# Moving v's evictions and a cast from VectorE to ScalarE, taking epsilon into a logarithm's bias, and placing the side work anew

## The diff under test

The two evictions per block that bring v from PSUM to SBUF go from VectorE to ScalarE. So does the cast of the first FFN's rest to bfloat16. VectorE no longer adds epsilon to the variance in an instruction of its own: ScalarE's logarithm gets it as its bias, from a column that GpSimd fills once, and the later step that multiplied by variance + epsilon adds it in the same instruction. The exponential that makes the first guess of 1 / sqrt now writes to another tile. Nearly all rows of the table of places change; some of them are shown, `-` the old and `+` the new.

```diff
-        r0 = mv[:, :, :, 1]
-        nq, rstd = lnv, ve
+        nq, r0, rstd = lnv, ve, ve
+        epsc = sb("epsc", [P, 1])
...
-        ln_stat = [signal(f"ln_stat{n}", 2 * NT + 1) for n in range(5)]
+        ln_stat = [signal(f"ln_stat{n}", 2 * NT) for n in range(5)]
...
-        row("p_in", 1, 0, PE=[6.2, 11, 12, 20.2], ACT=[6, 12, 12.1, 21])
+        row("p_in", 1, 0, PE=[6.2, 13.2, 14, 18.1], ACT=[5, 12.2, 14, 17.2])
-        row("q_stat", None, -1, ACT=[43.2], DVE=[24, 24.1, 40])
+        row("q_stat", None, -1, ACT=[33.1], DVE=[10, 22, 22.1])
-        row("q_norm", None, -1, ACT=[52], DVE=[46])
+        row("q_norm", None, -1, ACT=[52], DVE=[36])
-        row("p_rows", 1, 0, SP=[28])
+        row("p_rows", 1, 0, SP=[49])
-        row("l_Z", 1, 0, SP=[67])
+        row("l_Z", 1, 0, SP=[51])
-        row("l_O", 0, 0, SP=[52])
+        row("l_O", 0, 0, SP=[68])
-        row("f_rest", None, 1, DVE=[62, 62.1, 62.2, 62.4])
+        row("f_rest", None, 1, ACT=[62], DVE=[61.1, 61.2, 62])
-        row("l_U", 0, 1, SP=[88])
+        row("l_U", 0, 1, SP=[94])
-        row("p_in", 0, 1, PE=[94.1, 95, 100.2, 101], ACT=[98, 99, 102.1, 105])
+        row("p_in", 0, 1, PE=[92, 96, 98, 101], ACT=[97, 98.1, 100, 102])
-        row("a_q", None, 2, PE=[119, 127], ACT=[121, 126])
-        row("a_v", None, 2, PE=[119.1, 126.1], DVE=[122, 127])
+        row("a_v", None, 2, PE=[118.1, 126], ACT=[119, 126])
+        row("a_q", None, 2, PE=[120, 124.2], ACT=[120, 123])
-        row("a_k", None, 2, PE=[123, 126], ACT=[123, 124])
+        row("a_k", None, 2, PE=[124, 125], ACT=[120.1, 125])
...
+            pool.memset(epsc[:, :], EPS).then_inc(eps_set.sem, 1)
...
             def root(b, n, k):
                 if k:
                     return
-                act.wait_ge(*ln_stat[n].by(b, 2 * NT + 1))
-                act.activation(lnv[:, n, :], ve[:, n, :], ACT.Ln).then_inc(ln_root[n].sem, 1)
+                act.wait_ge(*ln_stat[n].by(b, 2 * NT))
+                act.activation(lnv[:, n, :], mv[:, n, :, 1], ACT.Ln, bias=epsc[:, 0:1]).then_inc(ln_root[n].sem, 1)
                 act.wait_ge(*ln_root[n].by(b, 1))
                 act.activation(r0[:, n], lnv[:, n, :], ACT.Exp, scale=-0.5).then_inc(ln_root[n].sem, 1)
...
+            def attn_v(b, _, p):
+                act.wait_ge(*a_v_ps.by(b, p + 1))
+                act.copy(vx[:, 2 * p:2 * p + 2, :, 0:HD],
+                         bank("a_v", None, p).rearrange("p (i h d) -> p i h d", i=2, h=HEADS)).then_inc(a_vc.sem, 1)
...
+            def ffn_rest(b, _, k):
+                act.wait_ge(*f_rest.by(b, KD))
+                act.copy(xparts[:, 1, :, :], xrest).then_inc(f_lo.sem, 1)
...
                     dve.bn_aggr(mv[:, n, i, :], stats[:, n, i, :]).then_inc(st.sem, 1)
-                dve.wait_ge(*st.by(b, 2 * NT))
-                dve.tensor_scalar(ve[:, n, :], mv[:, n, :, 1], EPS, None, ALU.add).then_inc(st.sem, 1)
...
-                dve.tensor_tensor(nq[:, n, :], nq[:, n, :], ve[:, n, :], ALU.mult).then_inc(o.sem, 1)
+                dve.scalar_tensor_tensor(nq[:, n, :], mv[:, n, :, 1], EPS, nq[:, n, :], ALU.add, ALU.mult).then_inc(o.sem, 1)
...
-            def attn_v(b, _, p):
-                dve.wait_ge(*a_v_ps.by(b, p + 1))
-                dve.tensor_copy(vx[:, 2 * p:2 * p + 2, :, 0:HD],
-                                bank("a_v", None, p).rearrange("p (i h d) -> p i h d", i=2, h=HEADS)).then_inc(a_vc.sem, 1)
...
-                elif k == KD:
-                    dve.wait_ge(*f_rest.by(b, KD))
-                    dve.tensor_copy(xparts[:, 1, :, :], xrest).then_inc(f_lo.sem, 1)
```

More of the change, by code:

```diff
@@ L214, in block_kernel @@
         zero_set = signal("zero_set")
+        eps_set = signal("eps_set")
         cast_done = signal("cast_done")
@@ L303, in block_kernel @@
         row("a_score", None, 1,
-            PE=[1, 1.1, 2, 3, 3.1, 5, 6.3, 8.2, 10, 10.1, 10.4, 10.5, 14, 14.1, 15.1, 16, 18, 18.1, 20, 20.1, 21, 23, 25, 25.1, 27, 28, 30.2, 31.1, 33, 33.1, 34, 35, 35.1, 37, 38, 38.1, 40.2, 40.3, 42, 42.1, 44, 44.1, 45.1, 46, 48, 48.1, 49, 49.1],
-            ACT=[0, 0.1, 1, 2.1, 3, 3.1, 7, 7.1, 9, 9.1, 11, 11.1, 15, 15.1, 16, 17, 18, 18.1, 19, 20, 22, 22.1, 22.2, 22.3, 25.1, 26, 31, 31.1, 32, 32.1, 33, 33.1, 35, 35.1, 38.1, 38.2, 42, 42.1, 43, 43.1, 44, 44.1, 47, 47.1, 48, 48.1, 49, 49.1])
@@ L306, in block_kernel @@
-        row("d_gate1", 1, -1, PE=[6, 6.1], ACT=[1.1, 2], DVE=[5, 6])
-        row("p_in", 1, 0, PE=[6.2, 11, 12, 20.2], ACT=[6, 12, 12.1, 21])
[L308 to L317, removed]
-        row("q_stat", None, -1, ACT=[43.2], DVE=[24, 24.1, 40])
-        row("p_silu", 1, 0, ACT=[25])
-        row("p_x", 1, 0, PE=[30, 30.3], ACT=[28])
-        row("p_rows", 1, 0, SP=[28])
@@ L332, in block_kernel @@
-        row("p_sp", 1, 0, ACT=[58])
[L333 to L336, removed]
-        row("f_rest", None, 1, DVE=[62, 62.1, 62.2, 62.4])
-        row("f_gate", None, 1, PE=[65, 65.1, 65.2, 68, 68.1, 68.2], ACT=[63, 64, 64.1, 66, 66.1, 67])
-        row("f_silu", None, 1, ACT=[64.2, 68])
-        row("f_up", None, 1, PE=[65.3, 68.3, 68.4, 69, 70.1, 74], DVE=[66, 68, 68.1, 70, 72, 75])
@@ L357, in block_kernel @@
-        row("m_norm3", None, 1, ACT=[93.1], DVE=[94])
-        row("q_htail", None, -1, POOL=[94, 99, 100, 100.1, 102, 107, 113, 113.1, 115, 116, 116.1, 118])
-        row("p_in", 0, 1, PE=[94.1, 95, 100.2, 101], ACT=[98, 99, 102.1, 105])
-        row("q_hquant", None, -1,
-            DVE=[95, 95.1, 96, 96.1, 96.2, 96.3, 100.3, 101.2, 101.3, 101.4, 101.5, 101.6, 112, 113, 113.1, 113.2, 113.3, 113.4, 115, 116, 117, 118, 118.1, 118.2])
-        row("q_hturn", None, -1, PE=[98, 100, 107, 113.1, 118, 118.1, 121, 121.1], ACT=[101.1, 102, 112, 113.1, 117.1, 118, 122, 122.1])
@@ L363, in block_kernel @@
[L363 to L371, removed]
@@ L372, in block_kernel @@
-        row("p_silu", 0, 1, ACT=[106])
[L373 to L380, removed]
-        row("a_q", None, 2, PE=[119, 127], ACT=[121, 126])
@@ L382, in block_kernel @@
-        row("a_v", None, 2, PE=[119.1, 126.1], DVE=[122, 127])
-        row("l_O", 1, 0, SP=[122])
-        row("store", None, -1, SP=[122.1])
-        row("a_k", None, 2, PE=[123, 126], ACT=[123, 124])
+            PE=[1, 1.1, 1.2, 3, 3.1, 5, 7.1, 9, 10, 11, 13, 13.1, 16.1, 16.2, 17, 18, 19, 20, 22, 22.1, 23, 23.1, 24, 25, 27.1, 28.1, 29.2, 29.3, 30.2, 30.3, 31, 32, 33, 34, 34.3, 34.4, 39.1, 39.2, 41, 41.1, 43, 43.1, 45, 46, 47, 47.1, 49, 49.1],
+            ACT=[0, 0.1, 1, 2.1, 3, 3.1, 9, 9.1, 10, 10.1, 12, 12.1, 15, 16, 17, 17.1, 18, 19, 19.1, 20, 20.1, 20.2, 22, 22.1, 24, 25, 27, 28, 30, 31, 31.1, 32, 33, 33.2, 35.1, 35.2, 42.1, 42.2, 43, 43.1, 44, 44.1, 47, 47.1, 48, 48.1, 50, 50.1])
@@ new lines, in block_kernel @@
+        row("d_gate1", 1, -1, PE=[6, 6.1], ACT=[1.1, 2], DVE=[4, 4.1])
+        row("p_du1", 0, 0, POOL=[2])
+        row("p_in", 1, 0, PE=[6.2, 13.2, 14, 18.1], ACT=[5, 12.2, 14, 17.2])
+        row("d_out", 1, -1, PE=[6.3, 6.4, 7, 8], DVE=[8, 10.1])
+        row("p_conv", 1, 0, DVE=[7, 7.1, 7.2, 14, 14.1, 15, 15.1, 15.2, 15.3, 19, 19.1, 19.2])
+        row("a_mask", None, 1, POOL=[7, 12, 14, 14.1, 19, 20, 22, 22.1, 36, 37, 37.1, 39, 51, 51.1, 51.2, 51.3])
+        row("q_stat", None, -1, ACT=[33.1], DVE=[10, 22, 22.1])
@@ new lines, in block_kernel @@
+        row("a_qmask", None, 1, ACT=[13, 14.1, 25.1, 26])
+        row("l_X", 1, 0, SP=[14])
+        row("a_weigh", None, 1, PE=[14.1, 28, 39, 51])
+        row("a_sums", None, 1, PE=[16, 29, 46.1, 52], ACT=[14.2, 23, 42, 53], DVE=[16, 26, 50, 55])
+        row("l_Z", 0, 0, SP=[19])
+        row("p_silu", 1, 0, ACT=[22.2])
+        row("z_in", 0, 0, PE=[27, 29.1, 34.1, 34.2], ACT=[22.3, 26.1, 33.3, 35])
+        row("p_x", 1, 0, PE=[30, 30.1], ACT=[29])
+        row("d_gate0", 0, 0, PE=[37.1, 37.3], ACT=[36, 36.1], DVE=[40, 40.1])
@@ new lines, in block_kernel @@
+        row("q_norm", None, -1, ACT=[52], DVE=[36])
+        row("p_dt", 1, 0, PE=[37, 37.2, 44, 50], ACT=[37, 41, 46, 53.1])
+        row("z_silu", 0, 0, ACT=[38])
+        row("p_rows", 1, 0, SP=[49])
+        row("l_Z", 1, 0, SP=[51])
+        row("a_onturn", None, 1, PE=[53, 53.1], ACT=[55, 55.1])
+        row("l_g0", None, 1, SP=[54])
+        row("a_wo", None, 1, PE=[55, 57], DVE=[58, 59])
+        row("l_d0", None, 1, SP=[55])
+        row("q_quant", None, -1, DVE=[57, 59.4, 60, 61, 62.1, 69], POOL=[68, 76, 80])
@@ new lines, in block_kernel @@
+        row("p_sp", 1, 0, ACT=[58])
+        row("f_stat", None, 1, ACT=[58.1], DVE=[59.1, 59.2, 59.3])
+        row("f_turn", None, 1, PE=[59, 59.1], ACT=[61, 61.1])
+        row("f_norm", None, 1, ACT=[59], DVE=[59.5])
+        row("p_du0", 1, 0, POOL=[59])
+        row("f_rest", None, 1, ACT=[62], DVE=[61.1, 61.2, 62])
+        row("f_gate", None, 1, PE=[65, 65.1, 65.2, 67, 67.1, 67.2], ACT=[63, 63.1, 64, 66, 66.1, 67])
+        row("p_du1", 1, 0, POOL=[63])
+        row("f_silu", None, 1, ACT=[64.1, 69])
@@ new lines, in block_kernel @@
```

(52 more changed lines are left out.)

## What the kernel has to compute

```python
x = x + attention(layernorm(x))          # 16 heads of 16; chunked linear attention with squared scores
x = x + ffn_int8(layernorm(x))           # 768 hidden, silu(gate) * up, integer weights / 127
n = layernorm(x) * norm_g + norm_b       # inside the third step, around a layernorm of x as well
x = x + mamba_f(n) + flip(mamba_b(flip(n)))
x = x + ffn_fp4(layernorm(x))            # 704 hidden, block-wise FP4 quantisation of inputs and weights

def mamba(x):                            # 512 inner channels, 16 states, 512 steps
    u = silu(conv4(x @ Win_u)); z = x @ Win_z
    dt = softplus(low_rank(u) @ Wdt + bdt)
    h[t] = exp(dt[t] * A) * h[t-1] + (dt[t] * u[t]) * B[t]
    y = sum_n(h * C) + u * D
    return (y * silu(z)) @ Wout

def layernorm(x):
    return (x - mean(x)) * rsqrt(var(x) + 1e-5)
```

## Where the time went without the edit

| measure | value |
|---|---|
| median of 3 runs | 4967.09 us (4966.69 to 4967.93) |
| profiled execution, its own time | 4973.48 us |
| its span | 4971.8 us |
| VectorE (DVE) busy | 4489.6 us, 90% |
| TensorE (PE) busy | 4114.2 us, 83% |
| GpSimd (POOL) busy | 4066.5 us, 82% |
| ScalarE (ACT) busy | 3372.3 us, 68% |
| DMA | 710.98 MB, mean 143 GB/s |

### Profiler output for the unedited kernel

How to read it: one execution, slowest core, us unless ns; L and a number is a source line. 1 busy time by engine, 2 the same in 40 slices (tenths; PEclk the granted TensorE clock), 3 DMA queues, 4 the chain that set the end, 5 groups by cost and what they waited for, 6 DMA issues and landing times.

```text
span 4971.8 us, 68461 instructions
## 1 busy us (share of the span) xinstructions
PE 4114.2 (83%) x22237; PEld 2765.8 (56%) x22284; DVE 4489.6 (90%) x6148; ACT 3372.3 (68%) x5519; POOL 4066.5 (82%) x1994
## 2 busy tenths in 40 slices
PE   6787889888888888889788888988889788888766
PEld 3355555555555556555555555555555555556554
DVE  5489998999999999998999999999998999999895
ACT  4576767667676667767667676766767667776553
POOL 1387979888898888889888897888889888898894
PEclk8898999999999999999999999999999999999888
DMA  4244434444444444444444444444444444444441
GB/s 133 95 158 151 152 129 160 148 136 153 137 157 151 140 150 143 155 139 153 153 137 146 144 156 138 152 147 140 147 141 156 144 141 161 139 155 135 146 151 52
DMA packets 374324, 710.98 MB, mean 143 GB/s; under 512 B 45446, under 2 KB 82886, under 8 KB 371622
## 3 DMA queue, kind: packets, MB, share of 16 engines
q1 hardware_dynamic: 373974, 706.60, 43.7%
HBM read 688.55 MB, written 17.89 MB: 142 GB/s over the span
## 4 chain that ended last, share of the span: by engine, by line
DVE 48%; ACT 17%; issue 17%; PE 11%; POOL 5%; DMA 1%; DVEq 0%; SPq 0%; ACTq 0%; POOLq 0%
DVE psum L1293 14%; DVE arena_m L1301 11%; DVE arena_m L1293 8%; ACT psum L1037 5%; DVE arena_m L1260 3%; POOL arena_m L810 3%; ACT L861 2%; PE psum L1445 2%; ACT arena_a L911 1%; PE psum L1508 1%; DVE arena_a L1088 1%; PE psum L1371 1%; PE psum L1404 1%; PE psum L1480 1%; DVE stats L1133 1%
## 5 line engine op out<-in xcount | busy, mean ns | idle before, releaser
L810 POOL TENSOR_TENSOR arena_m<-arena_m 128x1024 f32<-128x1024 f32 x1024 | 2437.5, 2398 | 114.5 <-PE psum L1579 73.7
L1037 ACT ACTIVATE psum<-arena_m,Aneg 128x512 f32<-128x512 f32 x2048 | 1385.7, 691 | 788.6 <-DVE arena_m L1301 754.8
L1293 DVE TENSOR_TENSOR_SCAN psum<-psum,arena_m 128x512 f32<-128x512 f32 x1280 | 1541.6, 1217 | 165.6 <-ACT psum L1037 145.6
L1579 PEld LDWEIGHTS psum<-ident,arena_m 128*128 128x128 f32 x8192 | 999.8, 148 | 418.1 <-issue 286.3
L1579 PE MATMUL psum<-ident,arena_m 128*128 128x128 f32 x8192 | 1191.3, 286 | 41.7 <-POOL arena_m L817 34.0
L817 POOL TENSOR_TENSOR arena_m<-arena_m 128x1024 f32<-128x1024 f32 x384 | 914.4, 2381 | 327.9 <-DVE arena_m L1293 327.2
L1293 DVE TENSOR_TENSOR_SCAN arena_m<-psum,arena_m 128x512 f32<-128x512 f32 x768 | 931.5, 1213 | 49.2 <-ACT psum L1037 46.4
L1301 DVE TENSOR_TENSOR arena_m<-psum,arena_m 128x512 f32<-128x512 f32 x1280 | 859.3, 671 | 0.0
L1404 PE MATMUL psum<-arena_a 64*128 64x512 f32 (+3 forms) x2048 | 386.0, 472 | 111.1 <-ACT arena_a L911 62.5
L911 ACT ACTIVATE arena_a<-psum 128x512 f32<-128x512 f32 (+3 forms) x1024 | 381.9, 438 | 123.7 <-PE psum L1404 114.1
L1480 PE MATMUL psum<-wB,arena_a 128*128 128x352 f32 x1024 | 361.5, 481 | 40.3 <-ACT arena_a L961 16.1
(11 more groups left out here) (142 smaller groups left out, 6063.9 us busy)
## 6 DMA issues: line engine op xcount, KB each, us to landing
arena_m<-brow SPq DMA_DIRECT2D x2048, 256.0 KB, 3.7
wB<-kept_B SPq DMA_DIRECT2D x16, 1408.0 KB, 6.7
wU<-kept_U SPq DMA_DIRECT2D x32, 512.0 KB, 4.2
wU<-kept_Z SPq DMA_DIRECT2D x32, 512.0 KB, 4.5
wO<-kept_O SPq DMA_DIRECT2D x32, 512.0 KB, 5.1
wA<-kept_A SPq DMA_DIRECT2D x16, 768.0 KB, 5.7
wB<-kept_B SPq DMA_DIRECT2D x16, 768.0 KB, 4.4
wA<-kept_A SPq DMA_DIRECT2D x16, 640.0 KB, 4.8
```

Of the source, the lines that this page charges most:

```text
L810: pool.tensor_tensor(hb[s % HBS], bS[s % RBS].unsqueeze(1).to_broadcast([P, 2, T]), du[:, two, :], ALU.mult).then_inc(m_dbu.sem, 1)
L1037: act.activation(EB[j % EBS], dt[r][:, m, :], ACT.Exp, scale=Aneg[:, r, m, n:n + 1]).then_inc(m_dA.sem, 1)
L1293: dve.tensor_tensor_scan(v if by_pool(s) else EB[j % EBS], EB[j % EBS], v, 0.0, ALU.mult, ALU.add).then_inc(m_scan.sem, 1)
L1579: ins = pe.matmul(y[:, i * P:(i + 1) * P], hb[s % HBS][:, m % 2, i * P:(i + 1) * P], ident[:, :], start=False, stop=(n == NS - 1 and i == ...
```

## Expected

The prediction took VectorE to bound the kernel where the change acts. From 4967 us it subtracted 73 us of VectorE work and added 10 us of scan waits, giving 4904 us, with a range of 4868 to 4948 us.

## On the chip

The kernel now needs 1.8% less time.

The changed kernel takes 4879.49 us (median of 4 runs, 4876.99 to 4880.15), the kernel before 4967.51 us beside it (4966.69 to 4975.24): 88 us less, a ratio of 0.9818 with a 95% interval of 0.9801 to 0.9835. The profiled execution took 4880.15 us.

What follows compares the result with a forecast made beforehand.

Steps and rivals of the forecast that it cites:

- VectorE's own stream is the path: On VectorE's in-order stream of scans, products and side work, removing a microsecond of side work shortens the span by nearly as much.
- 73 us less of VectorE's busy time: VectorE loses v's evictions (21.7 us), the cast (36.0) and epsilon's addition (20.0), 77.7 us, less 4.6 us given back.
- 4.6 us for the longer form of a norm step: In the rstd step, a tensor_tensor becomes a scalar_tensor_tensor; at 561 against 504 ns, 80 executions give back 4.6 us.
- ScalarE takes 38 us and has room: ScalarE takes 32 evictions and 16 casts, an estimated 38 us; it already waits 788.6 us before the decay exponentials.
- 10 us of it come back as scan waits: About a quarter of ScalarE's added 38 us makes exponentials late and returns as 10 us of VectorE scan waits.
- The new places count as zero: The other pieces' new places in the table count as zero, with a wide margin, as they can remove or make waits.
- The other side of the forecast: New places make exponentials late so often that VectorE's 145.6 us of scan waits double, giving 5040 us; chance of slower 0.10.

## Review

### Why the prediction was right in the time and wrong in its steps

The main cause of the 88 us is that VectorE, which bounds the kernel, lost the cast and the addition of epsilon: with these two moves alone, and all pieces at their old places but the subtraction that waits for the cast (one slot later), the kernel took 4897.66 us, 71 us less than the 4968.36 us of the kernel before on that chip. Only a part of the 71 us is work: the 16 casts and 80 additions come to 25 us by their shortest executions. Most of the rest is waiting for GpSimd that the profile counts as VectorE's busy time, an estimated 214 us before and 155 us there. The move of v and the new places add the other 18 us, and only together. Added to the two moves, v's move at the old places made it 4942.26 us, and the new places with v kept on VectorE 4942.39 us, so that each alone costs 45 us; with both the kernel took 4879.49 us. The new places with the old division of work took 5058.36 us, 92 us more than the kernel before.

- **VectorE's own stream is the path: right in the main.** Taking the cast and the additions from it gave 71 us at the old places, though ScalarE was busy 18.5 us longer. But the busy time that the prediction took as VectorE's work holds, of 4489.6 us, an estimated 214 us of waiting for GpSimd, so GpSimd's products lie on the path too.
- **73 us less of VectorE's busy time: the sum right (76.7 us), its parts wrong.** The forecast took each removed instruction as worth the duration that the profile gave. Part of that duration was waiting for GpSimd: a cast of 0.69 us that begins during one of GpSimd's products lasted 2.68 us. When such an instruction goes, its wait can pass to the next one or vanish, by the places. At the old places the cast and the additions, priced at 56.0 us, gave 71 us together; at the new places they were worth other sums. The cast was priced at 36.0 us for 16 executions; put back into the changed kernel it cost 12 us, about 16 times its shortest execution of 694 ns, and the subtraction behind it was then 15 us shorter (34.7 us against 50.2). The additions of epsilon were priced at 20.0 us; put back at the new places they cost 109 us, as single ones of 0.17 us of work stood up to 8.3 us behind GpSimd. The evictions of v were priced at 21.7 us; put back at the new places they cost 63 us, since VectorE then waited 89.5 us for TensorE in front of them.
- **4.6 us for the longer form of a norm step: wrong.** The old tensor_tensor took 504 ns on average and the new scalar_tensor_tensor 163 ns. The difference of 561 against 504 ns, from which the price was taken, was waiting for GpSimd; both forms have a shortest execution of 161 ns.
- **ScalarE takes 38 us and has room: right in size.** It took 35.4 us.
- **10 us of it come back as scan waits: too small.** The waits of all scans for exponentials rose from 192.0 us (145.6 + 46.4, of which the prediction read the first group alone) to 227.0 us. That VectorE's idle time fell all the same is due to other waits: the 37.2 us in front of v's evictions left VectorE, and the wait in front of the gating by silu(z) fell from 40.8 to 16.7 us.
- **The new places count as zero: the step that failed.** They cost 92 us with the old work, 45 us once the cast and the additions have moved, and are worth 63 us once v has moved too (4942.26 to 4879.49 us). The forecast of 4904 us came near by luck: this gain and the loss from v's move at the old places, 45 us, largely cancel, and the two other moves gave 71 us where all three were priced at 73.

The other side of the forecast was scan waits that double through late exponentials. A part of it is real: at the old places v's eviction on ScalarE came behind an exponential, TensorE waited 2.56 us for the bank that v left, the scores and their squares came late, and with them the exponentials of the next slots. The scans' waits for exponentials went from 182.0 us with v on VectorE to 257.6 us. In the changed kernel, as in the kernel before, the scans of slots 2 to 8 wait less than 0.3 us each on average.

Two things stay open. The cast and epsilon weren't tried one by one at the old places, nor the later slot of the subtraction without them, so the 71 us aren't divided: that subtraction alone fell from 45.0 to 24.1 us. And which of the many moved rows makes v's move pay wasn't isolated: that the attention's projections stand in another order in slots 118 to 126 is the likely one, but that is argued, not shown.

### What to carry to other kernels

When work is taken from the bounding engine, the shortest execution of the group tells its work; where the mean is far above it, look for what the rest waits for. That wait may move on, vanish or grow with the places, so neither figure is a price: 16 casts, 11 us by the shortest and 36.0 us as counted, were worth 12 us at the new places, and 80 additions, 14 us and 20.0 us, were worth 109. A move to an engine that works in program order needs its slot chosen with what stands behind it: the same eviction was worth 63 us in one table and cost 45 us in another. Before a change of work and of schedule is judged as one, run each alone: here the schedule alone lost 92 us, and the sum of both still won 88.

### What the runs showed of the hardware

VectorE doesn't always get its turn between instructions of GpSimd that follow each other without a gap. An addition on 128x4 elements, 0.17 us when GpSimd is idle, lasted 8.28 us, through the end of one GpSimd product and three more of 2.35 us each; 12 of the 80 additions did so in the changed kernel with the addition of epsilon back on VectorE. It does get it at other times: in the kernel before, 12 of the casts waited for one product and ran before the next, which the profile records as following without a gap and which then lasted 2.79 us in place of 2.35. What decides between the two isn't shown. In the changed kernel 14 of the 80 first norm steps still stand 4.7 to 5.1 us each, 70 us in all, where the shortest takes 0.10. The profile counts the whole time as VectorE busy, so it stands in no list of waits; what gives it away is a group whose mean is several times its shortest execution (170, 1205 and 8317 ns as least, median and greatest of the 80 additions). Instructions with an operand in PSUM show none of it: the 2048 scans of the changed kernel keep to 1.15 to 1.23 us.
